# First expert layer from weights split once in DRAM, in 128-row pieces, with packed second-layer weights

### Which function is being tuned?

```python
def _L0_ffn_ref(x, gate_w, gate_b, gate_center, w1, b1, w2, b2):
    # x 64x196x192, w1 4x192x768, b1 4x768, w2 4x768x192, b2 4x192
    scores = jnp.einsum('bnc,ce->bne', x, gate_w) + gate_b
    p_experts = jax.nn.softmax(scores - gate_center, axis=-1)
    expert = jnp.argmax(p_experts, axis=-1).reshape(-1)
    xt = x.reshape(-1, c)
    h = jax.nn.gelu(jnp.einsum('tc,ech->eth', xt, w1) + b1[:, None, :], approximate=False)
    out_all = jnp.einsum('eth,ehc->etc', h, w2) + b2[:, None, :]
    out = jnp.take_along_axis(out_all, expert[None, :, None], axis=0)[0]
    return out.reshape(b, n, c)

h = _L0_tok_ref(x, L0_tok_W, L0_tok_b)
h = h + _L0_attn_ref(_layernorm(h, axis=-1), ...)
h = h + _L0_ffn_ref(_layernorm(h, axis=-1), ...)
```

### What does the change do?

Each expert's W1 is loaded once during the first phase as 128 rows and 64 rows (the 64 twice, in the lower and the upper partitions), split there by VectorE and stored as a high and a low part in DRAM. W2, b1 and b2 are copied into one DRAM tensor with one row for each partition. In the second phase a tile loads both parts of W1 in one transfer, once the first layer that read the buffer is done, and W2 with both biases in another. The first layer has five products of 128 rows in place of six of 96: the last 64 of the 192 rows stand twice, once with the high and once with the low part of the token rows. The token rows are loaded with their last 64 values twice, in two transfers.

```diff
+KB = D - 128
+UP_JOBS = ((0, 0, 0), (1, 0, 0), (0, 0, 1), (0, 1, 0), (1, 1, 0))
+W2_ROW = KH * D + KH + D
...
-                for half in range(2):
-                    load_patches(sp, c, a, half, half * GTOK)
+                load_patches(sp, c, a, 0, 0)
+                for e in range(2):
+                    load_raw(sp, c, a, e, e)
+                load_patches(sp, c, a, 1, GTOK)
...
+    SPLIT_IN = {4: (0, 1), 6: (2,), 7: (3,)}
...
+                for e in range(E):
+                    sp.wait_ge(w_low, e + 1)
+                    sp.dma_start(dram["w1_part"][e, :, 0], w1_high[e % 2][:]).then_inc(w_stored, 16)
+                    sp.dma_start(dram["w1_part"][e, :, 1], c["w1"][e % 2][:]).then_inc(w_stored, 16)
+                    if e + 2 < E:
+                        sp.wait_ge(w_stored, 32 * (e + 1))
+                        load_raw(sp, c, a, e % 2, e + 2)
+                for e in range(E):
+                    row = dram["w2"][e]
+                    sp.dma_start(row[:, 0:KH * D].rearrange("p (k d) -> p k d", k=KH),
+                                 a["w2"][e].rearrange("(k p) d -> p k d", k=KH)).then_inc(w2_stored, 16)
+                    sp.dma_start(row[:, KH * D:KH * D + KH], a["b1T"][e]).then_inc(w2_stored, 16)
+                    sp.dma_start(row[:, KH * D + KH:W2_ROW], a["b2"][e].partition_broadcast(128)).then_inc(w2_stored, 16)
                 for g in range(2, GROUPS):
                     sp.wait_ge(patch_done, (g - 1) * GT)
                     load_patches(sp, c, a, g % 2, g * GTOK)
...
+                sp.wait_ge(w_stored, 32 * E)
+                sp.wait_ge(w2_stored, 48 * E)
                 for j in range(2):
                     expert = expert_of(sp, c, j)
-                    load_w1(sp, c, a, j, expert)
-                    load_w2(sp, c, a, j, expert)
+                    load_part(sp, c, dram, j, expert)
+                    load_w2(sp, c, dram, j, expert)
...
                 def step(i, u):
+                    for e in SPLIT_IN.get(u, ()) if isinstance(i, int) and i == 0 else ():
+                        low, high = c["w1"][e % 2], w1_high[e % 2]
+                        dve.wait_ge(c["w1_loaded"][e % 2], 48 * (e // 2 + 1))
+                        nc.vector.tensor_scalar(high[:].bitcast(I32), low[:].bitcast(I32), UPPER, None,
+                                                ALU.bitwise_and).then_inc(w_high, 1)
+                        dve.wait_ge(w_high, e + 1)
+                        nc.vector.tensor_tensor(low[:], low[:], high[:], ALU.subtract).then_inc(w_low, 1)
...
+def load_raw(sp, c, a, u, e):
+    for dst, src in ((c["w1"][u][:, 0, :], a["w1"][e, 0:128, :]), (c["w1"][u][0:KB, 1, :], a["w1"][e, 128:D, :]),
+                     (c["w1"][u][KB:128, 1, :], a["w1"][e, 128:D, :])):
+        sp.dma_start(dst, src).then_inc(c["w1_loaded"][u], 16)
+def load_part(sp, c, dram, u, expert):
+    sp.dma_start(c["w1_part"][u][:].bitcast(F32), dram["w1_part"][bass.ds(expert, 1)].rearrange("o p n k f -> (o p) n k f"))\
+        .then_inc(c["part_loaded"][u], 16)
+def load_w2(sp, c, dram, u, expert):
+    sp.dma_start(c["w2"][u][:], dram["w2"][bass.ds(expert, 1)].rearrange("o p f -> (o p) f")).then_inc(c["w2_loaded"][u], 16)
...
                 def load_rows(u, row):
-                    sp.dma_start(x_in[u][:], dram["rows"][bass.ds(row, TILE), :].rearrange("(p i) d -> p i d", p=128))\
-                        .then_inc(x_loaded[u], 16)
+                    row = dram["rows"][bass.ds(row, TILE), :].rearrange("(p i) d -> p i d", p=128)
+                    sp.dma_start(x_in[u][:, :, 0:D], row[:, :, 0:D]).then_inc(x_loaded[u], 16)
+                    sp.dma_start(x_in[u][:, :, D:KB + ROW], row[:, :, 128:ROW]).then_inc(x_loaded[u], 16)
...
                         load_rows(u, row)
-                        wait(sp, w_low, by_tile, passed)
-                        load_w1(sp, c, a, u, expert)
+                        wait(sp, up_done, sp.snap(i * (2 * KH) + (1 + u) * KH), passed)
+                        load_part(sp, c, dram, u, expert)
                         wait(sp, down_done, by_slot, passed)
-                        load_w2(sp, c, a, u, expert)
+                        load_w2(sp, c, dram, u, expert)
...
                 def split(j, u):
-                    wait(dve, w_loaded[u], round_of(j, u, WL))
-                    wait(dve, w_high, j)
-                    nc.vector.tensor_scalar(w1_upper[:].bitcast(I32), w1[u][:].bitcast(I32), UPPER, None,
-                                            ALU.bitwise_and).then_inc(w_masked, 1)
-                    dve.wait_ge(w_masked, j + 1)
-                    nc.vector.tensor_tensor(w1_part[u][1][:], w1[u][:], w1_upper[:], ALU.subtract).then_inc(w_low, 1)
-                    wait(dve, x_high, j)
+                    wait(dve, x_high, 2 * j)
...
-                    for k in range(ND):
-                        dve.wait_ge(x_masked, ND * j + k + 1)
-                        nc.vector.tensor_tensor(xn_part[u][1][:, k, :], p_t[k][:, 0:TILE], x_upper[:, k, :],
-                                                ALU.subtract).then_inc(x_low, 1)
+                    dve.wait_ge(x_masked, 2 * j + 1)
+                    nc.vector.tensor_tensor(xn_part[u][1][:, 0, :], p_t[0][:, 0:TILE], x_upper[:, 0, :],
+                                            ALU.subtract).then_inc(x_low, 1)
+                    dve.wait_ge(x_masked, 2 * j + 2)
+                    nc.vector.tensor_tensor(xn_part[u][0][KB:128, 1, :], p_t[1][KB:128, 0:TILE], x_upper[KB:128, 1, :],
+                                            ALU.subtract).then_inc(x_low, 1)
...
                 def copy_upper(j, u):
-                    act.wait_ge(w_masked, j + 1)
-                    nc.scalar.copy(w1_part[u][0][:], w1_upper[:]).then_inc(w_high, 1)
                     act.wait_ge(x_masked, ND * (j + 1))
-                    nc.scalar.copy(xn_part[u][0][:], x_upper[:]).then_inc(x_high, 1)
+                    nc.scalar.copy(xn_part[u][0][:, 0, :], x_upper[:, 0, :]).then_inc(x_high, 1)
+                    nc.scalar.copy(xn_part[u][0][0:KB, 1, :], x_upper[0:KB, 1, :]).then_inc(x_high, 1)
...
                     for m in range(KH):
                         wait(pe, gelu_done, KH * j + m - 3)
-                        jobs = [(k, wp, xp) for k in range(ND) for wp, xp in HIGH_LOW]
-                        for n, (k, wp, xp) in enumerate(jobs):
+                        for n, (wp, k, xp) in enumerate(UP_JOBS):
                             mm = nc.tensor.matmul(p_h[(KH * u + m) % 4][:, 0:TILE],
-                                                  w1_part[u][wp][:, k, m * 128:(m + 1) * 128], xn_part[u][xp][:, k, :],
-                                                  start=n == 0, stop=n == len(jobs) - 1)
+                                                  w1_part[u][:, wp, k, m * 128:(m + 1) * 128], xn_part[u][xp][:, k, :],
+                                                  start=n == 0, stop=n == len(UP_JOBS) - 1)
```

More of the change, by code:

```diff
@@ L71 @@
 UPPER = -4096
-HIGH_LOW = ((0, 0), (0, 1), (1, 0))
+KB = D - 128
+UP_JOBS = ((0, 0, 0), (1, 0, 0), (0, 0, 1), (0, 1, 0), (1, 1, 0))
+W2_ROW = KH * D + KH + D
 def wait(engine, sem, value, passed=None):
@@ L281, in attend @@
         number = sb("number_f", [128, GT])
+        w1_high = [sb(f"w1_high{i}", [128, 2, HID]) for i in range(2)]
         pad = sb("pad", [128, SLOTS, ROW])
@@ L334, in attend @@
             sem(n) for n in ("pad_set", "iota_set", "table_step", "table_done", "padded"))
+        w_high, w_low, w_stored, w2_stored = (sem(n) for n in ("w_high", "w_low", "w_stored", "w2_stored"))
         (eps_h_done, rstd_h_done, gate_step, gate_done, top_e, tied_done, first_done, chosen_f, chosen_done, rank_done,
@@ L787, in ps @@
             return ctx.enter_context(nc.psum_tensor("experts_" + name, [p, 512], F32))
-        x_in = [sb(f"x_in{u}", [128, SLOTS, ROW]) for u in range(2)]
-        w1, w2, b1, b2, w_loaded = c["w1"], c["w2"], c["b1"], c["b2"], c["w_loaded"]
+        x_in = [sb(f"x_in{u}", [128, SLOTS, KB + ROW]) for u in range(2)]
+        w1_part, part_loaded, w2_loaded = c["w1_part"], c["part_loaded"], c["w2_loaded"]
+        w2 = [c["w2"][u][:, 0:KH * D].rearrange("p (k d) -> p k d", k=KH) for u in range(2)]
+        b1 = [c["w2"][u][:, KH * D:KH * D + KH] for u in range(2)]
+        b2 = [c["w2"][u][:, KH * D + KH:W2_ROW] for u in range(2)]
         h1b2 = [sb(f"h1b2_{u}", [128, SLOTS, D]) for u in range(2)]
@@ L797, in experts @@
         neg_half = sb("neg_half_e", [128, 1])
[L798 to L803, removed]
+        xn = [sb(f"xn_e{u}", [128, SLOTS, D + KB]) for u in range(2)]
+        xn_part = [[sb(f"xn_part{part}_{u}", [128, 2 - part, TILE], F32R) for part in range(2)] for u in range(2)]
+        x_upper = sb("x_upper", [128, 2, TILE])
         hT = sb("hT", [128, KH, TILE])
         y_out = [sb(f"y_out{u}", [128, SLOTS, D]) for u in range(2)]
-        p_t = [ps(f"p_te{k}", KD) for k in range(ND)]
+        p_t = [ps(f"p_te{k}") for k in range(2)]
```

(39 more changed lines are left out.)

### Where does the old version spend its time?

The page is one execution under the profiler, slowest core; times in us unless marked ns, Lnnn a source line. Parts: engine busy times, 40 slices in busy tenths (PEclk is TensorE's granted clock), DMA queues, the critical chain, the costliest instruction groups (busy, mean ns, idle before and its releaser), DMA issues. The chain is left out here.

```text
span 1350.1 us, 23080 instructions
## 1 busy us (share of the span) xinstructions
PE 1188.5 (88%) x7356; PEld 1088.8 (81%) x7356; DVE 1050.5 (78%) x1508; ACT 563.2 (42%) x1516; POOL 939.2 (70%) x848
## 2 busy tenths in 40 slices
PE   4899899999999999999989860799999999999996
PEld 4678778788788887878878650799999999999995
DVE  0799999999999999999999941666666666665662
ACT  1344444444444444444444430434343434344432
POOL 0366888989989889889888894355555555555552
PEclk9999999999999999999999995799999999999998
DMA  7202202022022020220200005345454545454540
GB/s 253 82 2 83 81 17 97 17 92 97 13 98 91 17 97 19 92 95 13 98 13 13 15 16 161 91 117 149 118 163 115 163 116 163 121 155 129 150 138 6
DMA packets 77578, 120.30 MB, mean 89 GB/s; under 512 B 14078, under 2 KB 50794, under 8 KB 77504
## 3 DMA queue, kind: packets, MB, share of 16 engines
q1 hardware_dynamic: 67616, 99.82, 24.3%
q0 software_dynamic: 9888, 19.54, 4.1%
HBM read 97.68 MB, written 22.62 MB: 89 GB/s over the span
## 5 line engine op out<-in xcount | busy, mean ns | idle before, releaser
L706 POOL TENSOR_TENSOR at_av_prod<-at_weight,at_qv 128x1536 f32<-128x1536 f32 x196 | 438.5, 2259 | 70.4 <-PE at_p_yT L453 69.4
L529 DVE TENSOR_TENSOR at_qk_prod<-at_qv,at_p_k 128x2304 f32<-128x2304 f32 x98 | 249.9, 2550 | 9.5 <-ACT at_qv L508 3.9
L571 DVE TENSOR_REDUCE at_score<-at_qk_prod 128x288 f32<-128x2304 f32 x98 | 249.3, 2544 | 0.0
L987 PE MATMUL experts_p_he<-experts_xn_part,experts_w_part 96*128 96x384 f32 x1296 | 239.0, 341 | 3.1 <-DVE experts_xn_part L926 3.1
L999 PE MATMUL experts_p_oe<-w,experts_hT 128*128 128x192 f32 x1296 | 225.7, 329 | 13.0 <-DVE experts_y_out L938 13.0
L987 PEld LDWEIGHTS experts_p_he<-experts_xn_part,experts_w_part 96*128 96x128 f32 x1296 | 228.4, 190 | 3.5 <-issue 3.5
L999 PEld LDWEIGHTS experts_p_oe<-w,experts_hT 128*128 128x128 f32 x1296 | 208.9, 190 | 23.1 <-DVE experts_y_out L938 23.1
L399 PE MATMUL at_p_h<-WT,x_sb 128*128 128x196 f32 x1176 | 214.7, 333 | 2.1 <-DVE at_h_sb L543 1.4
L958 ACT ACTIVATE experts_hT<-experts_p_he,b 128x384 f32<-128x384 f32 x216 | 125.5, 581 | 216.4 <-PE experts_p_he L987 216.4
L453 PE MATMUL at_p_yT<-ident,at_av_prod 128*128 128x128 f32 x1764 | 211.0, 274 | 4.2 <-POOL at_av_prod L706 4.2
L887 POOL DMA_INDIRECT out<-experts_y_out,experts_token x108 | 109.9, 1017 | 141.6 <-DVE experts_y_out L938 120.2
(11 more groups left out here) (122 smaller groups left out, 1514.8 us busy)
## 6 DMA issues: line engine op xcount, KB each, us to landing
w<-w SPq DMA_DIRECT2D x72, 576.0 KB, 4.5
x_sb<-xT SPq DMA_DIRECT2D x84, 448.0 KB, 6.0
experts_x_in<-rows SPq DMA_DIRECT2D x36, 295.5 KB, 3.1
b<-b SPq DMA_DIRECT2D x36, 96.0 KB, 3.8
rows<-at_pad SPq DMA_DIRECT2D x7, 295.5 KB, 3.5
out<-experts_y_out,experts_token POOLq DMA_INDIRECT x108, 4.0
rows<-at_rows,at_slot POOLq DMA_INDIRECT x98, 2.6
w_nat<-tok_W SPq DMA_DIRECT2D x1, 576.0 KB, 4.5
```

The lines of the kernel that those rows point to most:

```text
L529: nc.vector.tensor_tensor(qk_prod[:].rearrange("p (h k f) -> p h k f", h=HEADS, k=HEADS), q.broadcast_to([128, HEADS, HEADS, DV]), k.broad ...
L571: nc.vector.reduce_sum(score[t.parity][:, t.two * HEADS:(t.two + 1) * HEADS] .rearrange("p h k s -> p (h k s)"), qk_prod[:].rearrange("p ( ...
L706: last = nc.gpsimd.tensor_tensor(piece.rearrange("p (k h d) -> p k h d", k=HEADS, h=h1 - h0), w[:, :, h0:h1].broadcast_to(shape), v.unsque ...
L987: mm = nc.tensor.matmul(p_h[(KH * u + m) % 4][:, 0:TILE], w1_part[u][wp][:, k, m * 128:(m + 1) * 128], xn_part[u][xp][:, k, :], start=n == ...
```

### How long did it take before?

| what | before |
|---|---|
| time, median of 3 runs | 1353.68 us (1352.85 to 1357.36) |
| the profiled execution's time | 1352.18 us |
| its span in the trace | 1350.1 us |
| TensorE matmul busy | 1188.5 us, 88% |
| VectorE busy | 1050.5 us, 78% |
| GpSimd busy | 939.2 us, 70% |
| ScalarE busy | 563.2 us, 42% |
| moved by DMA | 120.30 MB, mean 89 GB/s |

### What was expected?

The prediction took TensorE to bound the second phase. Its terms, -39 - 8 + 12 + 3 + 3 = -29 us, gave 1325 us, set at 1327 us for possibly larger costs, range 1310 to 1354 us.

### What happened to the run time?

| what | before | after |
|---|---|---|
| time, median of 4 runs each | 1354.38 us (1352.85 to 1357.36) | 1300.85 us (1299.42 to 1302.3) |
| span of the profiled execution | 1350.1 us | 1297.4 us |
| TensorE matmul busy | 1188.5 us, 88% | 1144.1 us, 88% |
| VectorE busy | 1050.5 us, 78% | 947.2 us, 73% |
| moved by DMA | 120.30 MB | 171.41 MB |

What follows compares the result with a forecast made beforehand.

Steps and rivals of the forecast that it cites:

- TensorE is the bound: Second phase: TensorE sets the 13.41 us tile, standing still only 0.36 us; busy 434.85 of 450 us.
- The price of the six products: First layer, second phase: dropping six of a tile's 36 products saves 1.10 us a tile, 39 us over 36 tiles.
- The gap: Second phase: TensorE's 0.36 us wait a tile for VectorE's sum mostly closes without the W1 split, saving 8 us.
- The costs: Added time up to the second phase: 12 us for splits, 3 us for raw W1 waits, 3 us for larger loads.
- the splits in the first phase: First phase: four W1 splits on busy VectorE, 15 us by second-phase durations, put at 12 us as some may hide.
- waits for the raw W1: First phase: waiting for the unsplit W1 to load may add 3 us.
- the passage to the second phase: Before the first tile: larger part loads queue ahead of the rows, 7 us less the first split's 3.7, so 3 us.
- The other side, the transfers: Second phase: 2.9 MB a tile may delay the output scatter, holding the step near 13.5 us, 1375 us; chance of slower 0.15.

### Why the prediction named the right direction and too small a gain

**The main cause.** The change is 53.5 us faster (ratio 0.9602 [0.9581, 0.9624]) because the split of W1 no longer stands in a tile. It stood in two closed chains around TensorE. One went from the end of the second layer over the load of W2 and the biases, for which the split waited, to the sum that the last 12 products of a tile's second layer wait for: 13.4 us a tile. Behind it stood one of VectorE and GpSimd alone, 12.7 to 13.0 us in most tiles. With both gone a tile takes what TensorE needs for five products a block in place of six, 11.73 us. The parts of the change, made in the kernel before or undone in the kernel after, one at a time (each ratio is to the kernel before on the chip of that run; it took 1349.46 us there for the rows "both of these" and "three loads", and 1354 to 1355 us for the others):

| kernel | time, us | ratio to before |
|---|---|---|
| before, five products a block | 1356.13 | 1.0001 [0.9981, 1.0021] |
| before, split waits for W1 alone | 1331.9 | 0.9829 [0.98, 0.9857] |
| before, both of these | 1321.97 | 0.9801 [0.9783, 0.982] |
| after, split put back in each tile | 1344.64 | 0.9935 [0.991, 0.9961] |
| after, six products a block | 1339.55 | 0.989 [0.9861, 0.9919] |
| after, three loads for W2 and biases | 1301.84 | 0.9653 [0.9635, 0.9671] |
| after | 1300.85 | 0.9602 [0.9581, 0.9624] |

**"TensorE is the bound" was wrong as a cause.** TensorE was busy for 97% of the second phase, and the prediction took that for the bound. With six of 36 first-layer products taken out of the kernel before, nothing was gained: TensorE's gaps ahead of the last 12 products of each tile grew from 13.0 to 48.9 us in all, and the mean step stayed (13.48 and 13.45 us). The chain of waits of the kernel before had said so: its largest piece, 29.1%, was the landing of the biases, and TensorE's largest part was 16.4%, in the second layer. The chain was only 0.66 us a tile longer than TensorE's work (13.41 in the tile read, against the 12.75 us measured with the wait cut), so the engine looked full.

**The price of the six products was right, on a condition that the prediction did not state.** It put 1.10 us a tile, 39 us, for six of a tile's 36 first-layer products. The first layer fell from 6.41 to 5.36 us (start to start of what follows), 38 us in 36 tiles, and a sixth product a block put into the kernel after cost 38.7 us. They are worth this only since the chains are gone.

**The gap was mis-sized: 8 us forecast, 23 us measured.** This is the largest miss. The gap is TensorE's wait for VectorE's sum in each tile. The prediction read 0.36 us from the matmuls, whose ends are modelled, and expected most of it to close. The weight loads of the same products stood still for 0.64 us a tile, 23.1 us in all, and all of it closed: the 36 tiles took 61.0 us less, of which the products' 38 leave 23 for the gap. The reason given, that the split holds up the sums, was half of it. With the wait for the load cut and the split still on VectorE the gap also closed, at six products a block, and 23 us were gained (1331.9 us). But at the five products of the change VectorE's time counts too: with the same two instructions put back into the kernel after, without any wait for a load, the gap was 1.00 us again, the step 12.99 us and the time 1344.64 us.

**The costs were put too high: 18 us forecast, 8.3 us measured.** For the splits in the first phase the prediction took 12 us and for waits for the raw W1 3 us. Three of the four splits took 2.7 us, not 3.74, since the subtraction's longer time in the second phase held a wait for GpSimd (1.75 us where it started first, 2.8 where GpSimd's addition did); the fourth, beside GpSimd's multiplications, took 5.2 us. The first two, 5.3 us, fell partly into 3.0 us in which VectorE had stood idle, and the first score came 1.8 us later, which is within the scatter of the other traces (43.5 to 45.9 us with the old first phase). No wait for the raw W1 is seen. The last score came 8.1 us later. For the passage to the second phase 3 us were forecast, for larger first loads that the rows queue behind less the first tile's split, and 0.2 us measured: the first transposes came another 1.5 us later, 0.9 us of it for the rows' second transfer, while the rows landed 2.8 us after their issue as before, and the split that the first tile no longer needs gave 1.3 us back. So the first product came 8.3 us later in all.

**The other side, the transfers, did not come.** A tile's 2.9 MB took a share of 0.72 of the DMA engines at 236 GB/s, against 0.46 at 131 GB/s before; that is 328 and 285 GB/s for a full share, so they got cheaper by the byte, where the prediction had the same price. GpSimd's waits for the scatter's landing fell from 64.8 to 36.7 us in the second phase. TensorE did not wait.

The two terms, gap and costs, explain the miss: 15 us on the gap and 10 us on the costs, taken from the 1327 us forecast, leave 1302 us.

**What stays open.** The kernel after was not run with the passes of the first phase left out, so the 8 us there are read from the traces and not from a run; the last scores of the eight traces, 783.8 to 786.7 us against 791.9 to 794.9, put them at 5 to 11. Five products a block and the cut wait together, in the kernel before, gave two kinds of steps, 12.8 and 11.7 us; which kind it is follows in all 34 from whether GpSimd's addition or VectorE's subtraction starts first, but what sets that order was not shown.

### What carries over to other kernels?

An engine that is busy for 97% of a stage is not yet its bound: follow the chain of waits once around the loop, and take the engine's work for the bound only if the chain is that work. A load that is on one semaphore with later loads waits for all of them; giving the early one its own semaphore was worth 23 us here (1331.9 against 1354.66 us), without moving any work. Read gaps of TensorE from the weight loads, and take the duration of a VectorE instruction for another place from where GpSimd is not at work beside it.

### What did the runs show of the hardware?

VectorE's subtraction with two inputs (96 x 1536) took 1.75 us alone and 2.7 to 2.9 us where GpSimd's addition (128 x 576, with two inputs as well) had started before it. It was not slowed evenly: in the kernel before with five products a block and a semaphore of its own for W1, whichever of the two started first, by as little as 0.02 us, kept its pace (1.75 us, or 1.33 to 1.42 for the addition), and the other lasted about as long as if it had waited for the first to end. VectorE's mask, with one input, acted likewise: in the kernel before the addition mostly started under it and took 1.8 us, and the mask took 0.96 us; beside GpSimd's multiplications in the first phase of the kernel after a mask took 2.20 us in place of 0.95. GpSimd's small cast behind the addition took 1.71 us while the subtraction was under way, and 0.19 us in the kernel after. The Trainium skill, "GPSIMD Engine Reference", Key points, says that GpSimd shares its SBUF interfaces with VectorE and contends with VectorE instructions that have two SBUF inputs; the traces agree (1.75 against 2.92 us). They show besides that even a short overlap costs the later one the rest of the earlier one's time.
